# Two 16-head attentions of a decoder: scores in row quarters, fp32 probabilities times values, one masked-key product a batch

**Profiler page.** The page is one execution under the profiler, slowest core; times in us unless marked ns, Lnnn a source line. Parts: engine busy times, 40 slices in busy tenths (PEclk is TensorE's granted clock), DMA queues, the critical chain, the costliest instruction groups (busy, mean ns, idle before and its releaser), DMA issues. The chain is left out here.

```text
span 809.3 us, 15107 instructions
## 1 busy us (share of the span) xinstructions
PE 694.0 (86%) x4446; PEld 484.2 (60%) x4462; DVE 526.3 (65%) x1429; ACT 437.2 (54%) x1416; POOL 196.8 (24%) x262
## 2 busy tenths in 40 slices
PE   3899999978959999997646799999767879999998
PEld 1566666656436666655434477777544545677788
DVE  6888888882737777775598677878857661212132
ACT  1677777754124355546344388888635665333413
POOL 3444445500002222223121535344112220000000
PEclk9999999979979999999959599999879999999999
DMA  7100000000043453535000000000020000101001
GB/s 229 33 1 1 0 0 0 2 1 1 0 135 89 143 151 85 156 106 139 1 0 1 1 2 2 0 0 0 2 79 0 1 1 14 52 27 50 15 1 53
DMA packets 55703, 31.81 MB, mean 39 GB/s; under 512 B 1773, under 2 KB 53990, under 8 KB 55654
## 3 DMA queue, kind: packets, MB, share of 16 engines
q1 hardware_dynamic: 54933, 30.69, 13.4%
q10 hardware_dynamic: 720, 0.52, 0.2%
HBM read 20.07 MB, written 11.14 MB: 39 GB/s over the span
## 5 line engine op out<-in xcount | busy, mean ns | idle before, releaser
L871 ACT ACTIVATE wide_prob<-wide_pS,wide_mx 128x77 f32<-128x77 f32 x256 | 61.2, 355 | 86.3 <-DVE wide_mx L805 86.3
L573 POOL TENSOR_TENSOR self_kmask<-self_qk,headmask_s 128x512 f32<-128x512 f32 x64 | 66.1, 1063 | 77.9 <-DVE self_qk L517 77.9
L619 ACT ACTIVATE self_prob<-self_pS,self_mx 128x128 f32<-128x128 f32 x256 | 73.1, 370 | 21.8 <-DVE self_mx L521 21.5
L1297 DVE TENSOR_TENSOR eo<-ex_pE,b 64x512 f32 (+1 forms) x32 | 22.0, 688 | 90.3 <-PE ex_pE L1264 90.1
L861 POOL TENSOR_TENSOR wide_prob<-wide_prob,wide_rec 128x385 f32<-128x385 f32 (+1 forms) x48 | 41.9, 875 | 152.4 <-DVE wide_rec L812 152.4
L421 PE MATMUL self_pS<-self_kmask,self_qk 128*128 128x512 f32 x128 | 69.7, 628 | 2.6 <-POOL self_kmask L573 2.1
L1279 ACT ACTIVATE ex_hT<-ex_pH,ex_b 128x512 f32<-128x512 f32 x64 | 41.6, 688 | 54.8 <-DVE ex_b L1290 41.4
L619 ACT ACTIVATE cross_prob<-cross_pS,cross_mx 128x77 f32<-128x77 f32 x256 | 62.6, 337 | 10.3 <-DVE cross_mx L521 9.3
L758 PE MATMUL wide_pX<-wide_mixed,wide_probT 128*128 128x128 f32 (+1 forms) x320 | 46.7, 286 | 20.4 <-ACT wide_probT L879 12.0
L758 PEld LDWEIGHTS wide_pX<-wide_mixed,wide_probT 128*128 128x128 f32 (+1 forms) x320 | 42.6, 196 | 32.5 <-ACT wide_probT L879 11.5
L1264 PEld LDWEIGHTS ex_pE<-w,ex_hT 128*128 128x128 f32 x512 | 58.3, 192 | 3.3 <-issue 3.3
(11 more groups left out here) (239 smaller groups left out, 1603.1 us busy)
## 6 DMA issues: line engine op xcount, KB each, us to landing
wide_mixed<-wide_mixed_hbm SPq DMA_DIRECT2D x16, 576.0 KB, 4.4
wide_mixed_hbm<-wide_made SPq DMA_DIRECT2D x7, 616.0 KB
w<-in_L_ffn_w_dram SPq DMA_DIRECT2D x16, 256.0 KB, 2.9
x<-in_x_dram SPq DMA_DIRECT2D x4, 256.0 KB, 4.2
out_dram<-cb_res SPq DMA_DIRECT2D x4, 256.0 KB, 2.3
wide_mixed<-wide_mixed_hbm SPq DMA_DIRECT2D x16, 40.0 KB, 4.4
ctx_raw<-in_ctx_dram SPq DMA_DIRECT2D x1, 616.0 KB
wide_mixed_hbm<-wide_made SPq DMA_DIRECT2D x1, 608.0 KB
```

Of the source, the lines that this page charges most:

```text
L573: pool.tensor_tensor(kmask[:, p, own, :], k.unsqueeze(1).broadcast_to([128, HG, K]), m.headmask[:, own].unsqueeze(2).broadcast_to([128, HG ...
L619: ins = act.activation(prob[:, g % 2, i, 0:K], SC(g)[:, i, :], ACT.Exp, bias=mx[:, g % 2, i:i + 1])
L871: ins = act.activation(prob[:, t % 2, C2 * h:C2 * h + C2], SC(g)[:, j, :], ACT.Exp, bias=mx[:, t % 2, h:h + 1])
```

**Old kernel.**

| what | value |
|---|---|
| median of 3 runs | 811.43 us |
| the profiled execution: time, span | 811.15 us, 809.3 us |
| self: first and last start of a score product | 15.7 and 166.6 us |
| cross: first and last start of a score product | 452.1 and 578.9 us |
| 20 to 160 us (self): PE, DVE, ACT, POOL busy | 132.0, 123.0, 104.6, 66.0 of 140 us |
| 460 to 580 us (cross): PE, DVE, ACT, POOL busy | 110.8, 97.7, 99.0, 48.0 of 120 us |
| granted TensorE clock in both stretches | 0.99 |

**Reference program.**

```python
# sublayer 1
Q, K, V = heads(x @ Wq), heads(x @ Wk), heads(x @ Wv)      # 16 heads, d_k = 8
scores = einsum('bhqd,bhkd->bhqk', rope(Q), rope(K)) / sqrt(8)
attn = softmax(where(causal, scores, -inf))
x = x + merge(attn @ V) @ Wo
# sublayer 5
q, k, v = heads(x @ Wq + bq), heads(ctx @ Wk + bk), heads(ctx @ Wv + bv)
x = x + merge(softmax(q @ k.T * 8 ** -0.5) @ v) @ Wo + bo
```

**Modification.** The head mask covers four heads instead of sixteen, so one GpSimd product a batch gives masked keys that serve all four groups: group g reads rows 32g to 32g+31 of queries and masked keys. Two groups are issued one after the other into two of three PSUM buffers. The turned probabilities are copied as fp32, by VectorE or ScalarE, and multiplied with fp32 values in one product a head. The sum of the rotary halves moves from VectorE to GpSimd. In cross the value bias is folded into an output bias, made once in the keys stage and added to x by GpSimd. The order of the statements is new, and the loops here and in the routing stage are written out.

```diff
-def walk(eng, n, lo, hi, body):
-
-    assert lo % 2 == 0 and (hi - lo) % 2 == 0
-    for t in range(lo):
-        body(t, t % 2)
-    with eng.Fori(lo // 2, hi // 2) as r:
-        body(2 * r, 0)
-        body(2 * r + 1, 1)
-    for t in range(hi, n):
+def walk(n, body):
+
+    for t in range(n):
         body(t, t % 2)
...
+            pe.matmul(pF[0][:, 0, :], bv_rows[:, :], m.wo1[:, :], start=True, stop=False)
+            pe.matmul(pF[0][:, 0, :], m.ones[0:1, 0:128], m.bo1[:, :], start=False, stop=True).then_inc(s.bias, 1)
...
-    W = 3 * DK + 1
+    W = DK + 1
+    ON_DVE = (0, 1, 3) if cross else (1,)
+    ON_ACT = tuple(g for g in range(NG) if g not in ON_DVE)
...
-        kmask = sb("kmask", [128, 2, H, K])
-        vx = sb("vx", [128, 2, H, W], BF16)
+        kmask = sb("kmask", [128, 2, HG, K])
+        vx = sb("vx", [128, 3, H, W])
+        prob, probT = sb("prob", [128, NG, HG, K]), sb("probT", [128, NG, HG, 128])
...
-                        ins = pe.matmul(SC(g), qk[:, q, 0, :], kmask[:, q, HG * g:HG * g + HG, :], start=True, stop=cross)
...
+            def scores(b, j):
...
+                for g in (2 * j, 2 * j + 1):
+                    v, rows = 4 * b + g, slice(32 * g, 32 * g + 32)
+                    wait(pe, s.ex, v - 2)
+                    ins = pe.matmul(SC(v), qk[rows, b % 2, 0, :], kmask[rows, b % 2, :, :], start=True, stop=cross)
+                    if cross:
                         ins.then_inc(s.sc, 1)
+                if not cross:
+                    for g in (2 * j, 2 * j + 1):
+                        pe.matmul(SC(4 * b + g), m.ident16[:, :], m.causal[:, :, :], start=False, stop=True).then_inc(s.sc, 1)
+
+            def turn(b, j):
...
+                    for i in range(HG):
+                        ins = pe.transpose(pT[g % 2][0:K, i, :], prob[:, g, i, :], m.ident[:, :])
...
-                            pe.matmul(O[qp][:, h, :], p1[:, gp % 2, i, :], vx[:, qp, h, :], start=True, stop=False)
-                            ins = pe.matmul(O[qp][:, h, :], p2[:, gp % 2, i, :], vx[:, qp, h, :], start=False, stop=True)
...
+                        ins = pe.matmul(O[b % 2][:, h, :], probT[0:K, g, i, :], vx[0:K, b % 3, h, :], start=True, stop=True)
...
+            for t in range(N):
+                b, c = t - 1, t - 2
+                if valid(b):
+                    scores(b, 0)
+                if valid(t):
...
+                        for i in range(4):
+                            ins = pe.matmul(pP[:, i, :], m.wqk[:, i, :], xnT[:, t % 2, :], start=True, stop=True)
...
+                if valid(c):
+                    turn(c, 1)
+                    weigh(c, 0)
+                if valid(b):
+                    scores(b, 1)
...
+                if valid(b):
+                    turn(b, 0)
+                if valid(c):
+                    weigh(c, 1)
...
-                        act.activation(p1[:, g % 2, :, :], pT[g % 2][:, :, :], ACT.Copy, scale=PSCALE).then_inc(s.pt1, 1)
...
-                        dve.scalar_tensor_tensor(out=p2[:, g % 2, :, :], in0=pT[g % 2][:, :, :], scalar=PSCALE,
-                                                 in1=p1[:, g % 2, :, :], op0=ALU.mult, op1=ALU.subtract).then_inc(s.ptc, 1)
...
+            def keep(b, g):
+                if g in ON_DVE:
+                    keep_turn(dve, b, g)
+                    dve.tensor_copy(probT[0:K, g, :, :], pT[g % 2][0:K, :, :]).then_inc(s.dve_turn, 1)
...
-                for g in range(NG):
-                    wait(pool, s.sc, 4 * (t - 2) + g + 1)
-                    own = slice(HG * g, HG * g + HG)
-                    pool.tensor_tensor(kmask[:, p, own, :], k.unsqueeze(1).broadcast_to([128, HG, K]),
-                                       m.headmask[:, own].unsqueeze(2).broadcast_to([128, HG, K]), ALU.mult).then_inc(s.km, 1)
...
+                    pool.tensor_tensor(qk[:, q, :, :], rot[:, 0, :, :], rot[:, 1, :, :], ALU.add).then_inc(s.q, 1)
...
+                pool.tensor_tensor(kmask[:, q, :, :], k.unsqueeze(1).broadcast_to([128, HG, K]),
+                                   m.headmask[:, :].unsqueeze(2).broadcast_to([128, HG, K]), ALU.mult).then_inc(s.km, 1)
+                if cross:
+                    wait(pool, s.xn, t + 1)
+                    pool.tensor_tensor(m.x[:, t, :], m.x[:, t, :], m.cross_bias[:, :], ALU.add).then_inc(s.yb, 1)
```

More of the change, by code:

```diff
@@ L40 @@
 AHEAD = 12
-BG, BV, BD, BQ, GAMMA, SGAMMA, B1 = range(7)
+BG, BV, BD, BQ, GAMMA, SGAMMA, BVX, B1 = range(8)
 N_ROWS = B1
@@ L167, in load_block @@
     s = Sems(nc, ctx, "ld", "ident self_w rot ones")
-    rows = (d.L1_attn_bg, d.L1_attn_bv, d.L1_attn_bd, d.L1_xattn_bq, d.L1_ffn_norm_gamma, d.L1_ffn_slot_norm_gamma)
+    rows = (d.L1_attn_bg, d.L1_attn_bv, d.L1_attn_bd, d.L1_xattn_bq, d.L1_ffn_norm_gamma, d.L1_ffn_slot_norm_gamma,
+            d.L1_xattn_bv)
     with nc.Block() as block:
@@ L236, in keys_block @@
 def keys_block(nc, ctx, m):
-    s = Sems(nc, ctx, "kb", "prep ctx_t ctx_tc vec_t vec_c wt turn turned fold folded kT kTc sn_t bf")
+    s = Sems(nc, ctx, "kb", "prep ctx_t ctx_tc vec_t vec_c wt turn turned fold folded kT kTc sn_t bf bvb bias biasc")
     KB = 4
@@ L251, in keys_block @@
         slots2 = sb("slots2", [128, 4, 128], F32)
+        bv_rows = sb("bv_rows", [128, 128], F32)
         ss = sb("slot_ss", [128, 4], F32)
@@ L293, in _ @@
             ins.then_inc(s.sn_t, 1)
+            pe.wait_ge(s.bvb, 1)
+            pe.wait_ge(s.folded, 8)
+            pe.matmul(pF[0][:, 0, :], bv_rows[:, :], m.wo1[:, :], start=True, stop=False)
+            pe.matmul(pF[0][:, 0, :], m.ones[0:1, 0:128], m.bo1[:, :], start=False, stop=True).then_inc(s.bias, 1)
         @block.scalar
@@ L323, in _ @@
             act.activation(m.snT[:, :], pSn[:, :], ACT.Copy, scale=m.gg[:, 0:1]).then_inc(s.vec_c, 1)
+            act.wait_ge(s.bias, 1)
+            act.activation(m.cross_bias[:, :], pF[0][:, 0, :], ACT.Copy).then_inc(s.biasc, 1)
+            act.wait_ge(s.biasc, 1)
             act.wait_ge(s.vec_c, 3)
@@ L366, in narrow_attention @@
 def narrow_attention(nc, ctx, m, name, K, cross, loads=None):
-    s = Sems(nc, ctx, name, "xn xt xtc proj q km vp v1 v vx sc mx ex pt pt1 ptc pv red nrm ot otc y res stats zero "
-             + ("ctxc" if cross else "rope1"))
+    s = Sems(nc, ctx, name, "xn xt xtc proj q rope km vp vx sc mx ex pt act_turn dve_turn pv red nrm ot otc y res stats ones yb")
     wv, wo = (m.wv1, m.wo1) if cross else (m.wv0, m.wo0)
-    PSCALE = 2048.0
-    W = 3 * DK + 1
+    W = DK + 1
+    ON_DVE = (0, 1, 3) if cross else (1,)
+    ON_ACT = tuple(g for g in range(NG) if g not in ON_DVE)
     with ExitStack() as tmp, nc.Block() as block:
@@ L394, in narrow_attention, with turned, keep_turn @@
         att, attT = sb("att", [128, 128]), sb("attT", [128, 128])
-        pS = [pb(f"pS{i}", [128, HG, 128]) for i in range(2)]
+        pS = [pb(f"pS{i}", [128, 512]) for i in range(3)]
         pT = [pb(f"pT{i}", [128, HG, 128]) for i in range(2)]
[L397 to L401, removed]
-        heads = lambda x: x.rearrange("p (h w) -> p h w", h=H)
-        N = B + 3
-        LO, HI = 4, 14
+        pP, pX, pO = pb("pP", [128, 4, 128]), pb("pX", [128, 4, 128]), pb("pO", [128, 512])
+        XT, V, AT = range(3)
+        SC = lambda v: pS[v % 3][:, 0:HG * K].rearrange("p (a b) -> p a b", a=HG)
+        O = [pO[:, H * W * q:H * W * (q + 1)].rearrange("p (h w) -> p h w", h=H) for q in range(2)]
+        Y = pO[:, 384:512]
+        heads = lambda x: x.rearrange("p (h w) -> p h w", h=H)
+        N = B + 4
+        def turned(eng, b, g):
+            if b < 0:
+                return
+            sem, order = (s.dve_turn, ON_DVE) if g in ON_DVE else (s.act_turn, ON_ACT)
+            wait(eng, sem, len(order) * b + order.index(g) + 1)
+        def keep_turn(eng, b, g):
+            wait(eng, s.pt, 4 * b + g + 1)
+            wait(eng, s.pv, 4 * (b - 1) + g + 1)
         @block.tensor
@@ L410, in _ @@
             pe.wait_ge(m.s_causal, 2)
-            def body(t, p):
-                for g in range(NG):
[L414 to L420, removed]
-                        ins = pe.matmul(SC(g), qk[:, q, 0, :], kmask[:, q, HG * g:HG * g + HG, :], start=True, stop=cross)
-                        if not cross:
-                            ins = pe.matmul(SC(g), m.ident16[:, :], m.causal[:, :, :], start=False, stop=True)
-                        ins.then_inc(s.sc, 1)
[L425 to L441, removed]
-                            pe.matmul(O[qp][:, h, :], p1[:, gp % 2, i, :], vx[:, qp, h, :], start=True, stop=False)
-                            ins = pe.matmul(O[qp][:, h, :], p2[:, gp % 2, i, :], vx[:, qp, h, :], start=False, stop=True)
[L444 to L478, removed]
@@ L480, in _ @@
-            walk(pe, N, LO, HI, body)
+            def scores(b, j):
+                if j == 0:
+                    wait(pe, s.q, b + 1)
+                    wait(pe, s.km, b + 1)
+                for g in (2 * j, 2 * j + 1):
[3 more added lines that the diff above has]
```

(231 more changed lines are left out.)

76 lines of the change are left out of this document (7 added, 69 removed).

**Predicted.** TensorE was taken to bound self-attention. Self +18 us, cross -2, folded bias about +1 in the keys stage and written-out loops minus perhaps one or two, against 811.2 us before, gave 826 us, between 790 and 840.

**Effect.** Slower: a run takes 17.6% more time than it did.

The changed kernel takes 957.1 us (median of 4 runs, 948.95 to 963.86) against 811.2 us before: ratio 1.176, 95% interval 1.169 to 1.184. The profiled execution took 963.86 us with a span of 962.0 us. It is the slowest of the four, at a mean granted clock of 0.80 where the others had 0.807 to 0.816 and a median of 955.9 us, and the ratio is of those three alone.

The account below looks back on a forecast made before the run.

Parts of the forecast that it names:

- The value products: Both attentions: sixteen fp32 value products at 0.215 to 0.23 us make 3.5 us a batch, 2.7 more than the 16-bit ones.
- The quartered scores: Both attentions: a pair of score products takes three quarters of today's time, saving 0.85 us a batch in self, 0.5 in cross.
- the work summed to 10.55 us a batch: Self-attention on TensorE: 8.7 + 2.7 - 0.85 = 10.55 us against 9.4, so 16 batches cost +18 us.
- The forecast's parts of a head group: Self-attention on TensorE: masked-key product 0.86 us, causal 0.22, four transposes 0.43, eight value products 0.2, from 101.93 to 103.77 us.
- Few waits: Self-attention: the change buys TensorE's waits, about 0.7 us, leaving a 10.55 us batch with few waits.
- The sum for cross: Cross-attention on TensorE: 6.0 + 2.7 - 0.5 - 0.4 (two bias products) = 7.8 us against 7.9, so -2 us.
- The half microsecond that the quartered scores were to give back: Cross-attention: overlapping quartered score products save 0.5 us a batch.
- The rival named as strongest: Both attentions: quarters fully side by side, fp32 loads at half price, about 8.9 and 6.8 us a batch, 785 us; faster 0.35.

**Why the prediction was wrong.**

It forecast 826 us between 790 and 840, slower; the kernel is slower, but at 957.1 us it loses 146 us and not 15.

- **The cause is TensorE's granted clock.** In self-attention it fell from 0.99 to 0.72 and in cross-attention from 0.96 to 0.59 of 2.4 GHz, in stretches where the engine was almost never idle (busy 192 of 192 us in cross). The forecast read every duration from rows at full clock and took for granted that the changed kernel would have that clock. This unspoken term is the step that failed. The number that shows it: when each fp32 value product moved 48 columns instead of 9, at the same pace of 1.72 us for eight heads and with the same instructions in the same order, the clock rose to 0.93 and 0.74 and the kernel took 891.7 us, 65 less.
- **What brings it down is two parts of the change together.** Fp32 value products keep TensorE loading weights (two loads, 214 ns a head) for nine moved columns; quartered scores use 32 of the 128 rows at a time. With bf16 value products in place of the fp32 ones the kernel took 777.5 us at a clock of 1.00 and 0.94 (self and cross); with the scores on all rows 901.7 us at 0.88 and 0.97; with both 801.8 us at 0.98 and 0.98. So the fp32 value products are the necessary part. The quartering, a saving of 24 us beside bf16 products, is a loss of 55 us beside fp32 ones.
- **The terms of single products were nearly right.** The value products were priced at 0.215 to 0.23 us a head and measured 0.214 at full clock. The quartered scores were said to save a quarter of a pair's time, 1.72 to 1.29 us in self; they took 1.06, a better overlap than that. In self the work summed to 10.55 us a batch; at full clock a batch lasted 11.1 us, of which 0.87 was a wait (next point). The forecast's parts of a head group (0.86, 0.22, 0.43 and 0.2 us) add up to 1.71 us and not to the 1.84 that it read for the whole group; four times these 0.13 us are missing from its 8.7.
- **"Few waits" in self was wrong.** The new order has the first value product of a batch wait until VectorE has added the previous output to x, as both share a PSUM buffer: 0.87 us of idle TensorE a batch at full clock, which would be 14 us over 16 batches. In the changed kernel itself the low clock hides more than half of it (5.9 us in all). The wait was there with bf16 products too. In this view of the engine's waits (engine, line waited for, us in total, times, longest) of the bf16 kernel, 60 to 150 us, it is the second row shown; the first is VectorE waiting for TensorE's scores.

```profile
DVE self_mx L498 <- PE self_pS L429: 20.8, 10, 2.1
...
PE self_pO L448 <- DVE x L538: 8.4, 10, 0.9
```

- **The sum for cross was too low as well.** It said 7.8 us a batch against 7.9 before, so 2 us saved in all. At full clock a batch with quartered scores and fp32 value products lasted 8.62 us (read in the run with 48 columns), 0.47 of it a wait of the first value product for ScalarE's copy of the values. The half microsecond that the quartered scores were to give back is not there: a pair takes 0.72 instead of 1.04 us, but the batch with full-row scores took 8.67 us, with 9 as with 48 columns, so what the scores save goes into waits and into the gaps between products.
- **What the clock cost, as an estimate.** From the first to the last score product a stage at full clock lasts 15.2 to 15.9 times its steady batch (in the runs with full-row scores). At full clock self would so take 169 to 177 us instead of 219.6, and cross 131 to 137 instead of 191.7: some 47 and 58 us. From the last score product to the first product of the stage that follows it took 10.4 and 8.5 us longer than before, with bf16 value products only 3.9 and 2.0; up to 13 us more are there, of low clock and of fp32 products still to be made, which no run separates. That is about 105 to 118 of the 152.7 us between the two profiled spans (809.3 and 962.0 us). The rest, 35 to 48 us, is dearer work and new waits, two to three times the 15 us of the forecast: at full clock throughout the kernel would take some 845 to 860 us, still above the range. No run had the changed kernel's exact work at full clock, so this division is computed from stretches and not measured as a whole.
- **The rival named as strongest was the wrong way round.** It asked whether TensorE's work might be cheaper than priced. The greater risk was on the other side: the same work at half the rate. At a clock of 0.50 the value products of eight heads take 3.28 us instead of 1.71.

The Trainium skill bears on this in "TensorE: Matmul & The Clock Gate", section "Part 1: The HAM clock gate": the array's clock is halved by default and set by how busy the engine has been recently, between 1.2 and 2.4 GHz. The two levels agree with the trace (the stretches of 3 us show 0.50 or 1.00, or a mix). Busyness as the profile counts it does not predict them: the cross stage is busy without a gap at 0.59 after the change, was busy 117 of 127 us at 0.96 before, and 131 of 134 us at 0.97 with fp32 value products and full-row scores. The same page, "Part 3: Packing small matmuls", section "The mechanism", says that work on different row groups of the array overlaps. The trace agrees, with 1.06 us for two row quarters instead of the 1.72 us for two products on all rows.

What stays open: which property of the instruction stream the clock answers to. The runs show that more moved columns and more rows raise it and that the order does not lower it, but not how the two are weighed, nor why self keeps 0.88 with full rows where cross returns to 0.97. It is not a function of the instructions alone either: in the run with 48 columns the same batch of cross ran at 1.00 in 8.62 us and, some 30 us earlier, at 0.50 in 14.96 us.

**What to carry to other kernels.**

A sum of durations on TensorE holds only as long as the granted clock does. Before replacing wide or 16-bit products by narrow fp32 ones, or full-row products by quarters, ask what the engine will mostly be doing, loading or multiplying, and carry a second sum at half the clock. Look at the clock row of the profile first when a stage is slower than its work; and judge two parts of a change together, since one that saves beside 16-bit products can cost beside fp32 ones.

**What the hardware showed beyond expectation.**

- An engine that is busy throughout can still be granted half its clock: 192 of 192 us busy at a mean of 0.59.
- Columns that nobody needs made a kernel faster: 48 moved columns instead of 9 took 1.72 us for eight heads instead of 1.71 at full clock, and the kernel went from 957.1 to 891.7 us.
- Two fp32 score products on neighbouring quarters of the rows, issued one behind the other, took 1.06 us with 512 columns and 0.71 to 0.72 with 308; two on all rows take 1.72 us with 512 and 1.04 with 308. In cross the batch was no shorter for it (8.62 and 8.67 us at full clock).
